# Moving an attention layer's first chunks to earlier slots of the mixer before it, and a residual's products ahead of the data they are added to

### What is the reference?

```python
h = _layernorm(x) * (1 + ca) + sa
x = x + ga * (h + _mamba2(h, ...))                # layer 0: the mixer
...
x = x + gb * _L0_ffn_ref(h, ...)                  # layer 0: experts (none kept: adds nothing)
...
h = _layernorm(x) * (1 + ca) + sa
Q = h @ Wq.T + bq; K = h @ Wk.T + bk; V = h @ Wv.T + bv
weights = softmax(Q @ K.T / sqrt(64))
x = x + ga * ((weights @ V) @ Wo.T + bo)          # layer 1: attention, one head of 128
h = _layernorm(x) * (1 + cb) + sb
logits = h @ Wr.T + br; top 2 of 8 experts
x = x + gb * _layer_norm(h + sum_e router_w[e] * expert_e(h), gamma, beta)   # the output
```

### What does the change do?

The value of sequence 0 (step -4) moves from slot 32 to slot 31, the scores of chunk 0 (step -3) from slot 33 to slot 32, and step -1 from slot 34 to slot 33; no step of the attention stands beside slots 34 and 35. In the last stage the products that bring a sequence's own rows into its bank are issued for two sequences before the experts' rows are waited for, and then always two sequences ahead. TensorE waits for the experts' last scatters before the first of them.

```diff
-        beside = {28: (-9,), 29: (-8,), 30: (-7, -6), 31: (-5,), 32: (-4,), 33: (-3, -2), 34: (-1,)}
+        beside = {28: (-9,), 29: (-8,), 30: (-7, -6), 31: (-5, -4), 32: (-3,), 33: (-2, -1)}
...
+            whole = lambda ap: ap.rearrange("p c d -> p (c d)")
+
+            def own_rows(b):
+                wait(pe, "f_n", NC * (b - 3))
+                wait(pe, "f_mv", NC * (b - 3))
+                sums = bank[b % 4][:].rearrange("p (c d) -> p c d", c=NC)
+                t_.matmul(sums, ident[:], row[:, b * NC:(b + 1) * NC, 0, 0:D], start=True, stop=False)
+
+            for c in range(UN):
+                pe.wait_ge(S[f"y_out{c}"], 16 * len(range(c, USED, UN)))
+            own_rows(0)
+            own_rows(1)
             for b in range(NB):
                 pe.wait_ge(S[f"y_in{b}"], 32)
-                wait(pe, "f_n", NC * (b - 3))
-                wait(pe, "f_mv", NC * (b - 3))
-                whole = lambda ap: ap.rearrange("p c d -> p (c d)")
-                sums = bank[b % 4][:].rearrange("p (c d) -> p c d", c=NC)
-                t_.matmul(sums, ident[:], row[:, b * NC:(b + 1) * NC, 0, 0:D], start=True, stop=False)
                 t_.matmul(bank[b % 4][:], ident[:], whole(yy_of(b)[:, 0]), start=False, stop=False)
                 t_.matmul(bank[b % 4][:], ident[:], whole(yy_of(b)[:, 1]), start=False, stop=True).then_inc(S["t_sum"], 1)
+                if b + 2 < NB:
+                    own_rows(b + 2)
```

### Where does the old version spend its time?

One profiled execution on the slowest core, in us unless ns is written; L12 is line 12 of the kernel. 1 busy time (PEld: TensorE's weight loads), 2 busy tenths in 40 slices (PEclk: granted clock), 3 DMA queues, 4 the chain that ended last, 5 costly groups with the idle time before them and its releaser, 6 DMA issues.

```text
span 594.5 us, 13809 instructions
## 1 busy us (share of the span) xinstructions
PE 529.9 (89%) x3457; PEld 445.4 (75%) x3457; DVE 449.6 (76%) x1657; ACT 340.0 (57%) x917; POOL 286.2 (48%) x348
## 2 busy tenths in 40 slices
PE   5779999999999999988999999844999999999592
PEld 3558888888888888756777777743999999999341
DVE  2767899999998888976888888883666666666177
ACT  4768686777768493444655555421666656556134
POOL 2143453635252535410165656672667666575243
PEclk9789999999999999998999999865999999999798
DMA  9299999999000000005410111112222222222483
GB/s 275 75 288 159 177 172 168 164 161 196 32 20 2 19 18 2 19 19 186 144 43 32 38 38 39 36 54 60 57 74 70 65 75 69 65 69 61 138 198 108
DMA packets 76395, 54.79 MB, mean 92 GB/s; under 512 B 10524, under 2 KB 69408, under 8 KB 76184
## 3 DMA queue, kind: packets, MB, share of 16 engines
q1 hardware_dynamic: 70352, 43.39, 37.3%
q0 software_dynamic: 4320, 8.99, 4.5%
q10 hardware_dynamic: 1640, 1.45, 0.8%
HBM read 40.62 MB, written 31.58 MB: 121 GB/s over the span
## 4 chain that ended last, share of the span: by engine, by line
PE 60%; issue 23%; DVE 6%; ACT 3%; DMA 3%; SPq 3%; ACTq 1%; POOL 0%; DVEq 0%
PE bank L1869 12%; PE bank L1887 11%; PE bank L703 5%; PE bank L705 4%; PE bank L704 4%; PE bank L821 4%; PE bank L818 3%; PE bank L750 2%; PE bank L842 2%; PE bank L761 2%; PE bank L828 2%; PE bank L813 2%; SPq L1244 2%; PE bank L743 2%; DMA arena<-in_conv_w 1%
## 5 line engine op out<-in xcount | busy, mean ns | idle before, releaser
L1333 POOL DMA_INDIRECT results<-arena x71 | 76.1, 1072 | 55.4 <-ACT arena L1432 50.9
L1869 PE MATMUL bank<-front,arena 128*128 128x128 f32 x568 | 78.5, 282 | 2.0 <-ACT front L1426 0.7
L1293 POOL DMA_INDIRECT queue<-arena,pos x64 | 63.1, 986 | 34.9 <-DVE x L1525 17.8
L1887 PE MATMUL bank<-h_all,front 128*128 x568 | 75.4, 276 | 0.1
L1869 PEld LDWEIGHTS bank<-front,arena 128*128 128x128 f32 x568 | 70.6, 195 | 5.3 <-issue 4.0
L301 POOL TENSOR_TENSOR arena<-arena,half_neg 128x1 f32<-128x1 f32 x32 | 17.6, 551 | 115.5 <-ACT arena L462 115.5
L1887 PEld LDWEIGHTS bank<-h_all,front 128*128 128x128 f32 x568 | 69.3, 192 | 0.3 <-issue 0.3
L1651 DVE COPY arena<-arena 128x516 f32 x71 | 35.9, 505 | 42.5 <-PE bank L1869 34.6
L1426 ACT ACTIVATE front<-bank 128x128 f32<-128x128 f32 x71 | 19.7, 278 | 54.5 <-PE bank L1860 39.6
L703 PE MATMUL bank<-h_hi,wc_hi 128*128 128x512 f32 x96 | 44.7, 466 | 3.0 <-ACT arena L456 3.0
L1754 PEld LDWEIGHTS bank<-front 128*128 128x128 f32 x256 | 36.0, 205 | 14.4 <-issue 14.4
(11 more groups left out here) (284 smaller groups left out, 1450.6 us busy)
## 6 DMA issues: line engine op xcount, KB each, us to landing
queue<-in_pad_rows SPq DMA_DIRECT2D x8, 2178.0 KB, 35.7
arena<-queue SPq DMA_DIRECT2D x71, 66.0 KB
rows<-mod_rows SPq DMA_DIRECT2D x8, 384.0 KB, 6.2
x_keep<-x SPq DMA_DIRECT2D x8, 256.0 KB, 3.1
arena<-in_w SPq DMA_DIRECT2D x1, 2048.0 KB, 9.0
h_all<-in_w SPq DMA_DIRECT2D x1, 2048.0 KB, 8.2
h_all<-results SPq DMA_DIRECT2D x8, 256.0 KB, 5.0
arena<-results SPq DMA_DIRECT2D x8, 256.0 KB, 5.3
```

What stands on the lines that cost most here:

```text
L1293: pool.indirect_dma_start(k.queue, bass.IndirectOffsetOnAxis(ap=pos[:, s, i, c0 + j:c0 + j + 1], axis=0), row[:, s * NC + c0 + j, i, :], N ...
L1333: pool.indirect_dma_start(k.results, bass.IndirectOffsetOnAxis(ap=xg[:, c, D:D + 1].bitcast(I32), axis=0), yw[:, c, :], None).then_inc(S[f ...
L1869: mm = t_.matmul(bank[(2 if g < NG // 2 else 6) + p][:, g * P:g * P + P], wc[:, p, g * P:g * P + P], xt[:, p, :], start=True, stop=True)
L1887: mm = t_.matmul(bank[4 + p][:, 0:D], ht[:, p, g * P:g * P + P], w2[:, e, g, :], start=(g == 0), stop=(g == NG - 1))
```

### What were the times without the change?

| what | value |
|---|---|
| time, median of 3 (lowest, highest) | 597.95 us (597.53, 598.25) |
| the profiled execution, its span | 596.37 us, 594.5 us |
| busy: TensorE, VectorE, ScalarE, GpSimd | 529.9, 449.6, 340.0, 286.2 us |
| TensorE busy in 261 to 271 us (end of the mixer), 2.80 us pieces from 262.4, 265.2 (2.90), 268.1 | 2.80, 2.47, 0.70 us |
| granted clock from 268.1 to 270.9, and from 270.9 to 276.1 | 1.00, 0.67 |
| granted clock from 553.5 to 560.8, and from 560.8 to 565.2 (start of the last stage) | 0.82, 0.52 |

### What happened to the run time?

About level: a run takes 0.46% more time than it did.

The changed kernel takes 599.51 us in the median of 42 runs, the kernel before 596.49 us in 42 runs beside it. The ratio is 1.0046 (95% interval 1.0033 to 1.0059): 2.7 us slower (the means of the runs, 599.35 and 596.60 us, differ by as much; the medians differ by 3.0).

The account below looks back on a forecast made before the run. The prediction took both changed places, the mixer's tail and the last stage, as latency-bound rather than bound by one engine's throughput. It summed 597.95 + 3.3 - 1.3 = 599.95, so 600.0 us, range 597.0 to 602.0.

Parts of the forecast that it names:

- The delay of slot 33 by the softmax: Mixer's tail: softmax of scores 0 stands before ScalarE's eviction L409; output products L842 start near 264.0 instead of 261.79 us.
- The value products, moved to slot 31: Mixer's tail: these products, now in slot 31, push slot 32 by some 0.4 us more.
- round trips of scores 1 and 2 in slot 33: Mixer's tail: with maxima and softmaxes, ahead of slot 34's transposes; empty slots 34 and 35 don't repay it; 0.7 us allowed.
- The tail in all: End of the mixer: the attention's chunk 0 would start near 274.2 instead of 270.92 us, +3.3.
- The last stage: Final stage: first own rows' products, 1.86 of 4.96 us, leave the path; later banks return a little; -1.3 us.
- The way to the other side: Softmax of scores 0 hides in waits of slots 33 to 35; tail gains about 1 us; 595.7 us; faster 0.17.

### Why was the prediction right, and which terms were mis-sized?

**The main cause: one softmax in ScalarE's program, ahead of an eviction that the mixer waits for.** The new table puts the attention's step -3, the scores of chunk 0 (scores 0), beside slot 32 of the mixer. On TensorE that place costs nothing: from slot 32's transposes to slot 33's it takes 257.43 - 253.47 = 3.96 us, and in the kernel before, with the value products in that place, it took 260.05 - 256.06 = 3.99. On ScalarE it means that the softmax of scores 0 stands ahead of slot 33's eviction L409, and this softmax waits for a maximum that VectorE makes only after all of its own slot 32. ScalarE stood idle for 1.62 us, L409 started at 260.13 us though its transposes were ready by 257.95, and the output products behind it came 3.87 us after slot 33's transposes instead of 1.74. With the whole change kept and only ScalarE's step -3 put behind that eviction, the distance was 1.74 again, the way from the key products of sequence 0 (key 0) to the attention's first step behind the mixer (step 0) went from 20.40 to 16.80 us (16.49 before the change), and the kernel took 596.0 us, 1.0006 (0.9986 to 1.0026) of the kernel before, where the whole change is at 1.0046 (1.0033 to 1.0059). That is 2.4 us of time for 3.6 us of distance; a slower start of step 0 in that kernel's profile (5.53 us instead of 4.77) would account for 0.8 of the difference; the rest is open.

That ScalarE doesn't step past a waiting instruction is what the Trainium skill says in "PSUM — Partial Sum Buffer", section "Engine vs sequencer instructions": the queues of ScalarE, VectorE and GpSimd are strict FIFO. The trace agrees: ScalarE sat idle until 259.45 us, though the input of the eviction next behind the softmax was ready by 257.95.

**The prediction's steps.** It forecast 600.0 us, slower by about 2 us; measured was slower by 2.7 us (2.0 to 3.5), at 599.51. That the two times lie within 0.5 us is in part luck: the forecast started from 597.95 us, the median of three executions, and the kernel before took 596.49 in 42.

- The delay of slot 33 by the softmax was put at 264.0 - 261.79 = 2.2 us. It is 3.87 - 1.74 = 2.13. Right in mechanism and size.
- The value products, moved to slot 31, were expected to push slot 32 by 0.4 us. Key 0 to slot 33 grew from 5.62 to 5.78, so 0.16: most of them fit into a wait of 0.53 us that TensorE had in front of slot 32 anyway.
- For round trips of scores 1 and 2 in slot 33, less what empty slots 34 and 35 give back, 0.7 us were allowed. From the output products to step 0 it was 10.75 - 9.13 = 1.62, so the term was too small, and it left out TensorE's clock. After its 3.35 us of idle time the granted clock was 0.64 in the next 3.8 us, and scores 1, query 1 and chunk 0's transposes took 3.93 us, against 2.24 at 2.4 GHz in the kernel with only ScalarE's softmax moved back behind the eviction, where the idle time was 1.22. The Trainium skill has this in "TensorE: Matmul & The Clock Gate", section "What's actually happening": the clock is throttled by default and recent activity releases it; the trace agrees, with 0.64 behind the long wait and 1.00 behind the short one. Neither the packed slot nor the clock costs this alone: with the softmax out of the way packing costs 0.1 us (9.27), and with step -1 put back beside slot 34 a clock as low (0.61) costs 0.2 (9.35). The loss of 1.6 comes where slow products push a step -1 that stands in slot 33.
- The tail in all (key 0 to step 0): +3.3 forecast, 20.40 - 16.49 = +3.9 measured. With the new table of slots alone the kernel took 600.34 us, 1.0077 (1.005 to 1.0103) of the kernel before, or 4.6 us more (3.0 to 6.1).
- The last stage was put at -1.3: own rows' products of 1.86 us off the path, less something for later banks. With that part alone the kernel took 594.19 us, ratio 0.9974 (0.9955 to 0.9993), 1.5 us less. Inside the profile the start gains 2.85 us, more than 1.86, as the first experts' rows then run nearly at full clock behind the early products (granted 0.95 instead of 0.62; 1.22 and 1.02 us a pair instead of 1.91 and 1.35); 0.97 is given back, since own rows of later sequences wait for ScalarE to free their bank.
- The two parts add up: 4.6 - 1.5 = 3.1 against 2.7 measured, inside the intervals.
- The way to the other side, that the softmax hides in waits of slots 33 to 35, didn't come: the wait reached step 0 in full (2.13 us of the 3.9), and the slower products came on top.

### What carries over to other kernels?

When two pipelines are merged slot by slot, a place for a step has to be found on each engine separately: a place that is free on the engine that does the products can be ahead of a critical eviction on another, and what counts there is when the step's input is ready, not how long the step takes (0.69 us of softmax cost 2.13 us). A delay that makes TensorE idle is to be priced twice, as the wait and as the slower products behind it: here 2.13 us and 10.75 - 9.27 = 1.5. The second price falls due only where those products are on the path: with step -1 at slot 34 it was 0.2 us at as low a clock. A program that does products with data on hand while it waits for a transfer gained their time here (1.86 us) and, from the clock, 0.99 more on the products that followed.

### What did the runs show of the hardware?

In the mixer's tail the granted clock was low behind 3.35 us of idle time (0.64 in the changed kernel, 0.61 with step -1 at slot 34, 0.59 with the table of slots alone) and stayed at 1.00 behind 1.22 us (the kernel before, and the one with ScalarE's step -3 later), and the products' pace shows it: a 128x512 pair took 1.92 us against 1.02.

It isn't settled by these runs what the clock does a few microseconds later. At the start of step 0 it was low in the changed kernel and in the one before (0.66 and 0.67 in the 5 us behind it) and lower with ScalarE's step -3 later (0.57), but with step -1 at slot 34 TensorE kept 1.00 there, with idle times almost equal to those of the kernel before (1.82 us before the last logits in both). From step 0's first transposes to the next ones took 4.77 us in the kernel before and 274.28 - 271.17 = 3.11 there, and the attention from step 0 to its last product took 395.94 - 271.17 = 124.8 us against 397.31 - 270.92 = 126.4. With one profile of each kernel it is not shown whether one kernel does both from run to run; a difference of this size, 1.7 us, is more than half of what the whole change cost.
